# GpSimd's sums of pair 5 ahead of y_diff of pair 2, ScalarE's V of pair 1 and C11 of Y ahead of pair 5's high parts

**Trace summary.** One profiled execution on the slowest core, in us unless ns is written; L12 is line 12 of the kernel. 1 busy time (PEld: TensorE's weight loads), 2 busy tenths in 40 slices (PEclk: granted clock), 3 DMA queues, 4 the chain that ended last, 5 costly groups with the idle time before them and its releaser, 6 DMA issues.

```text
span 140.0 us, 2338 instructions; the slowest of 8 cores (135.3 to 140.0 us)
## 1 busy us (share of the span) xinstructions
PE 124.8 (89%) x763; PEld 112.3 (80%) x763; DVE 108.1 (77%) x240; ACT 83.7 (60%) x209; POOL 81.2 (58%) x94
## 2 busy tenths in 40 slices
PE   6789786999989999919999999999999999999910
PEld 2268455888988999919999999999999999998900
DVE  0086289999999978929689679987965788899871
ACT  0431188853831498062787578669735899879740
POOL 0000001999999749996697996607240646922980
PEclk9999999999999999995999999999999999999997
DMA  2799888720000056004506801441077035044074
GB/s 26 159 280 184 252 321 344 227 85 0 0 0 0 0 165 219 0 0 99 205 0 208 279 2 42 149 151 28 12 196 219 4 123 176 0 158 146 0 298 152
DMA packets 8411, 17.18 MB, mean 123 GB/s; under 512 B 720, under 2 KB 2000, under 8 KB 8400
## 3 DMA queue, kind: packets, MB, share of 16 engines
q1 hardware_dynamic: 7680, 15.73, 36.3%
q10 hardware_dynamic: 720, 1.31, 3.0%
HBM read 12.85 MB, written 4.19 MB: 122 GB/s over the span
## 4 chain that ended last, share of the span: by engine, by line
PE 62%; DMA 10%; DVE 9%; POOL 7%; SPq 3%; ACT 3%; issue 3%; POOLq 1%; ACTq 0%; DVEq 0%
PE banks L426 56%; DMA raw<-in_xt 10%; PE banks L664 5%; DVE xo_lo L1215 4%; SPq L359 2%; POOL wr_lo L1680 2%; POOL xo_lo L1680 2%; DVE v_lo L1215 2%; DVE yt L1218 1%; SPq L328 1%; PE banks L676 1%; POOL wy_lo L1680 1%; POOL raw L1687 1%; POOLq L80 1%; POOL yt L1709 1%
## 5 line engine op out<-in xcount | busy, mean ns | idle before, releaser
L426 PE MATMUL banks<-xo_hi,m_hi 128*128 128x256 f32 (+1 forms) x100 | 30.3, 303 | 1.8 <-DVE m_lo L1215 1.2
L426 PE MATMUL banks<-xo_lo,m_hi 128*128 128x256 f32 (+1 forms) x100 | 30.1, 301 | 0.0
L426 PE MATMUL banks<-xo_hi,m_lo 128*128 128x256 f32 (+1 forms) x100 | 30.1, 301 | 0.0
L426 PE MATMUL banks<-wy_hi,xo_hi 128*128 128x384 f32 (+1 forms) x80 | 26.6, 333 | 3.2 <-DVE wy_lo L1215 3.1
L426 PE MATMUL banks<-wy_hi,xo_lo 128*128 128x384 f32 (+1 forms) x80 | 26.4, 330 | 0.0
L426 PE MATMUL banks<-wy_lo,xo_hi 128*128 128x384 f32 (+1 forms) x80 | 26.3, 329 | 0.0
L426 PEld LDWEIGHTS banks<-xo_hi,m_hi 128*128 128x128 f32 x100 | 19.0, 190 | 3.5 <-issue 2.8
L426 PEld LDWEIGHTS banks<-xo_lo,m_hi 128*128 128x128 f32 x100 | 19.1, 191 | 0.7
L426 PEld LDWEIGHTS banks<-xo_hi,m_lo 128*128 128x128 f32 x100 | 19.1, 191 | 0.7
L426 PEld LDWEIGHTS banks<-wy_hi,xo_hi 128*128 128x128 f32 x80 | 15.2, 190 | 4.0 <-DVE wy_lo L1215 3.3
L1680 POOL TENSOR_TENSOR wy_lo<-yt,wy_hi 128x384 fp32r<-128x384 f32 (+2 forms) x9 | 9.8, 1087 | 12.2 <-ACT wy_hi L865 4.7
(11 more groups left out here) (163 smaller groups left out, 314.2 us busy)
## 6 DMA issues: line engine op xcount, KB each, us to landing
x_in<-in_x SPq DMA_DIRECT2D x8, 512.0 KB, 4.6
raw<-in_xt SPq DMA_DIRECT2D x6, 512.0 KB, 4.6
out_y<-x_in SPq DMA_DIRECT2D x6, 512.0 KB, 3.0
wkt_raw<-in_wkt ACTq DMA_DIRECT2D x4, 256.0 KB, 9.1
wqt_raw<-in_wqt SPq DMA_DIRECT2D x4, 256.0 KB, 8.3
w_raw<-in_w SPq DMA_DIRECT2D x2, 512.0 KB, 14.7
adj_in<-in_adjt SPq DMA_DIRECT2D x8, 128.0 KB, 5.5
out_y<-x_in SPq DMA_DIRECT2D x3, 256.0 KB, 2.1
```

What stands on the lines that cost most here:

```text
L426: last = nc.tensor.matmul(to, lt[:, c, :], rt[:, c, :], start=opens and c == n == 0, stop=c == 1 and n == 2, skip_group_check=not opens)
```

**Timings so far.**

| what | value |
|---|---|
| time, median of 3 (lowest to highest) | 149.15 us (148.82 to 150.92) |
| time of the profiled execution | 141.77 us |
| its span (slowest core, core 4) | 140.0 us |
| spans of all cores | 135.3 to 140.0 us |
| mean granted TensorE clock of core 4 | 0.983 |
| TensorE busy | 124.8 us (89%) |
| VectorE busy | 108.1 us (77%) |
| ScalarE busy | 83.7 us (60%) |
| GpSimd busy | 81.2 us (58%) |

**Reference program.**

```python
output = einsum('bni,io->bno', feature, weight)
q = einsum('bni,io->bno', feature, wq)
k = einsum('bni,io->bno', feature, wk)
alpha = einsum('bno,bmo->bnm', q, k)
alpha = maximum(alpha, 0.0) * (graph != 0)
alpha = softmax(alpha, axis=1)
x = layernorm(x + einsum('bnm,bmo->bno', alpha, output))
# x (128, 128, 512) f32, adj (128, 128, 128) i32, weights (512, 512) f32
```

**Patch.** Two moves of calls in the program order of two engines; no instruction is added, removed or resized. On GpSimd the four sums of pair 5 (`s1_s3`, `s2_s4`) go from behind the low parts of pair 4 to ahead of `y_diff` of pair 2. On ScalarE the copy of the high parts of pair 5's sums S1 to S3 (`x_hi_s123(0, 5)`) goes behind `plain_u_high(1)`, the high part of V of pair 1, and `y_c11(0, 3)`, that of C11 of Y of pair 3.

```diff
@@ -1114,9 +1114,9 @@   (ScalarE)
             y_s1_copy(0, 3)
             y_hi_second_slot(0, 2)
             x_hi_a11(0, 5)
-            x_hi_s123(0, 5)
             plain_u_high(1)
             y_c11(0, 3)
+            x_hi_s123(0, 5)
             x_hi_a2(0, 5)
             y_hi_d_c21(0, 3)
             x_hi_s4(0, 5)
@@ -1810,13 +1810,13 @@   (GpSimd)
             w_low(S2)
             s1_s3(0, 4)
             s2_s4(0, 4)
+            s1_s3(0, 5)
+            s2_s4(0, 5)
             y_diff(0, 2)
             w_low(S3)
             w_low(S4)
             y_lo_first_slot(0, 2)
             x_lo_part(0, 4, S1, S4, 2)
-            s1_s3(0, 5)
-            s2_s4(0, 5)
             y_lo_second_slot(0, 2)
             x_lo_part(0, 4, S4, S4 + 1, 4)
             x_lo_part(0, 5, S1, S4, 2)
```

**Estimate beforehand.** The prediction took TensorE's idle and GpSimd's chain to A12 of pair 2 as the bound at 48 to 72 us: 3.06 - 0.35 = 2.7 us earlier, 2.6 us kept, so 149.15 - 2.6 = 146.5 us, range 145.0 to 148.6.

**Effect.** New time over old: 1.0471, so slower.

| what | before | after |
|---|---|---|
| median of 20 runs (lowest to highest) | 149.99 us (141.52 to 151.43) | 148.96 us (146.44 to 150.51) |
| recorded ratio after to before, 95% interval | | 1.0471 (1.0383 to 1.056) |
| span of the slowest core in the profile | 140.0 us | 147.5 us (core 3) |
| mean granted TensorE clock of that core | 0.983 | 0.821 |

The account below looks back on a forecast made before the run.

Parts of the forecast that it names:

- a gain read at full clock: Whole kernel: 2.6 us should reach the end, as TensorE is nearly without gaps from A12 to 120 us.
- the base: Whole kernel: the time before the change, 149.15 us, from which the prediction took 2.6 us.
- GpSimd's four sums set both waits: Before A11: ScalarE waits 5.41 us for pair 5's sums on GpSimd, and TensorE then idles 3.12 us.
- the cap by x of pair 6: At A12: GpSimd's low part of C12, behind pair 6's load, moves only 2.7 us; TensorE waits 1 to 2 us.
- the slow clock behind the old idle: From A11 to A12: granted clock 0.64 made TensorE reach A12 about 1.8 us later than at full clock.
- the delay of y_diff of pair 2: On GpSimd: sums of 3.06 us fill the 2.71 us idle, delaying y_diff about 0.35 us; later work comes 2.7 us earlier.
- the idle at A11: TensorE before A11: the 3.12 us idle shrinks to about 0.4 us, as ScalarE's copies start earlier.
- The rival: At 49 to 51 us sums slow VectorE, and new waits lower the clock: 149.6 us; no chance of its own given.

**Why the prediction was wrong.**

In what follows A11, S2 and A12 are block products of pair 2, in TensorE's order; A11 is the first product of the steady state. `y_diff` is GpSimd's subtraction on Y of pair 2, and P is the softmax.

**The cause of the outcome.** The recorded 4.7% is the difference between runs with cores that were granted about 0.82 of the clock and runs whose cores all had nearly the full clock, not that of two orders of instructions. It compares 148.60 and 148.16 us with 141.52 and 141.88 us. On two other chips, in 46 runs of the kernel before, every run with a core near 0.82 took 147.8 us or more, and every run without a core under 0.85 144.2 us or less; so the two times near 141.7 us belong to runs without such a core. Within one execution with the change core 3 (0.821) spans 147.5 us and core 5 (0.989) 134.1 us. Side by side on a chip, the change took the kernel from 146.25 to 143.91 us on one (ratio 0.9785, interval 0.9604 to 0.9966), to a ratio of 0.9889 (0.982 to 0.9957) on another, and of 0.9897 (0.9727 to 1.0067) on a third. Where every core had 0.93 or more, 141.9 us became 139.8. Nothing points to the change as the cause of the low clock: of the 20 runs of each kernel in the result, 18 before took 147.9 us or more and all 20 after had a core near 0.82, and on the two other chips such a core stood in 16 of 46 runs before and in 3 of 12 after. What settles how many runs get it is open.

**The step that failed: carrying a gain read at full clock over to the median.** The prediction took 2.6 us off 149.15 us. The 2.6 us had been read from an execution that took 141.77 us, all of whose cores were near 0.98; the median was 149.15. That 7.4 us gap stood in the table, and by the runs on the other chips it means that the timed runs were limited by a core near 0.82, on which TensorE's rate sets nearly all of the time. With the change such a core's chain of waits from 56 to 75 us is TensorE alone (core 3 of the profile after):

```profile
55.99 11.59 PE banks L426 x84
67.58 0.04 issue
67.61 5.83 PE banks L426 x36
73.44 1.58 PE banks L664 x6
```

ScalarE's copy of V of pair 1 now starts at 61.63 us on it, behind a 4.2 us wait for TensorE. The traces also tell how much there was to win. Counted from the start of the low parts of P of pair 0, A11 starts after 13.8 to 13.9 us on all 32 cores profiled with the kernel before, at mean clocks from 0.90 to 0.99: ScalarE's wait for GpSimd's sums set it, not TensorE's rate. With the change it starts after 12.3 to 12.4 us on the 24 cores near the full clock, 1.5 us earlier, but only after 13.2 to 13.4 us on the four cores at 0.82, without a wait, as TensorE's own early products end no sooner. That is 0.5 to 0.6 us earlier, if a core at 0.82 had the same 13.8 to 13.9 us before. This last is an estimate, as no trace of the kernel before has such a core; one of the nearest, core 5 of the first profile of the kernel before on another chip, had 0.81 from 52 us until A11 and still waited 1.44 us (49.28 + 13.81 = 63.09 us). Its A11, and that of core 3 after:

```profile
63.09 0.48 PE L426 MATMUL banks<-wy_hi,xo_hi 128*128 128x384 f32 x1 [1.44 <-DVE wy_lo L1215]
```

```profile
63.82 0.37 PE L426 MATMUL banks<-wy_hi,xo_hi 128*128 128x384 f32 x1
```

So the term of the sum, 2.6 us, was 0.4 to 0.7 us in the spans of the cores that set most runs (146.4 us before; 146.0 and 145.7 us with the change). The median moved 1.0 us, from 149.99 to 148.96, as it does among runs with a core near 0.82 alone: the 18 runs before of 147.9 us or more have a median of 150.0 us. The rest of the miss is the base: 149.15 us was the median of three runs, and that of twenty was 0.84 us higher. Either alone, the 1.6 us missing from the gain or the 0.8 us of the base, would have left the time within the range that ended at 148.6 us.

**Right, at the full clock: GpSimd's four sums set both waits.** The prediction said that ScalarE, and behind it TensorE, waited for the place of pair 5's sums in GpSimd's order. Moving these sums alone took the median from 146.25 to 144.92 us; moving ScalarE's copies alone took the idle away at A11 of pair 2 and gave it back, 3.3 us long, at S2 of Y of pair 4, for a median of 146.81 us.

**Half right, and in part luck: the cap by x of pair 6.** The prediction had TensorE reach A12 up to 4.5 us earlier and then wait 1 to 2 us for GpSimd's low part of C12, which stands behind the load of x of pair 6. In four profiles with the change the wait was 1.4 to 2.4 us on 8 of the 24 cores near the full clock, whose load took 4.4 us or more, and at most 0.44 us on the other 16. On these TensorE itself came only about 3 us earlier: 0.95 us of idle was left at A11 instead of 0.4, the early products themselves ended 0.65 us later behind P's low parts, and the slow clock behind the old idle had cost core 4 1.6 us (8.26 us from A11 to A12 against 6.7) instead of 1.8. So TensorE's part was put too high by 1.5 us, and only the cap kept this error out of the sum. Counted from the start of P's low parts, A12 comes 2.5 us and the end of the span 2.3 us earlier (means of 24 cores before and 20 with the change, on three chips). The loads of cores 5, 4 and 1 of the profile after took 3.32, 4.54 and 5.06 us, and TensorE waited 0.3, 1.7 and 2.1 us at A12. Why some loads take longer isn't shown. From the chain of waits, cores 5, 4 and 1:

```profile
58.63 3.32 DMA raw<-in_xt
```

```profile
59.88 4.54 DMA raw<-in_xt
```

```profile
61.44 5.06 DMA raw<-in_xt
```

**Mis-sized: the delay of y_diff of pair 2.** The prediction said 0.35 us, from the idle of 2.71 us and the 3.06 us of the sums. In fact y_diff still waited 0.26 us for VectorE: the sums were in time, but VectorE, now working beside them, was late. The low parts of P of pair 0 took 0.61 us for two before and 1.36 us after, and y_diff started 1.60 us behind their start before (51.05 - 49.45, core 4) and 2.30 us after (48.89 - 46.59, core 5). So 0.7 us, and 3.06 - 0.7 = 2.4 us, which agrees with the spans of the full-clock cores (137.7 to 135.2 us). That GpSimd's sums are the cause is shown by the two moves apart: with GpSimd's alone the two low parts took 1.35 to 1.36 us on all eight cores, with ScalarE's alone 0.61 to 0.62 us. VectorE before (core 4) and after (core 5):

```profile
49.45 0.61 DVE L1360 SCALAR_TENSOR_TENSOR p_lo<-expd,row_inv,p_hi 128x128 fp32r<-128x128 f32 x2 [0.58 <-ACT p_hi L933]
```

```profile
46.59 1.36 DVE L1360 SCALAR_TENSOR_TENSOR p_lo<-expd,row_inv,p_hi 128x128 fp32r<-128x128 f32 x2 [0.58 <-ACT p_hi L933]
```

The Trainium skill, GPSIMD Engine Reference, Specifications, says that GpSimd shares its SBUF interfaces with VectorE and that they contend where VectorE reads two inputs from SBUF, as this instruction does; the two rows agree. The same holds for the idle at A11, 1.0 us instead of the forecast 0.4: the low part of pair 5's A11 on VectorE, ahead of V of pair 1, took 1.32 us beside GpSimd's low parts against 0.77 us before, 0.55 us more. It too took 1.3 us with GpSimd's move alone and 0.77 us with ScalarE's alone.

**The rival.** It said that the sums would slow VectorE and that the new waits would make the clock fall again, for 149.6 us. The first half happened, at 0.7 us. The second did on 2 of the 24 cores near the full clock, behind waits of 2.1 and 2.2 us at A12. On core 1 of the profile after the granted clock was 1.00 ahead of the 2.1 us wait at A12 and 0.82 and 0.75 in the two stretches from there on, and from A12 to the end of its span it took 69.8 us, where the other three full-clock cores of this profile took 68.2 to 68.3; so this cost 1.5 us of its 140.3. On the core with the longest wait, 2.4 us, the clock stayed at 1.00. Core 1:

```profile
64.00:68.00 4.00, 4.00 (x34) 4.00 (x33) 2.32 (x7) 2.75 (x12) 1.36 (x2) 1.00 0.70 157
68.00:72.00 4.00, 1.88 (x9) 1.71 (x8) 3.26 (x8) 2.98 (x8) 3.92 (x6) 0.82 0.00 0
72.00:76.00 4.00, 4.00 (x20) 3.74 (x19) 2.35 (x7) 2.23 (x5) 2.94 (x4) 0.75 0.57 164
```

**What to carry to other kernels.**

Where the median of the timed runs stands well above the profiled execution (149.15 against 141.77 us here), the gaps in that profile don't belong to the runs that are to be made shorter; put the price of the step down once for the clock of the profile and once for the slower one, and compare kernels by cores of like clock on one chip. Take the base from more than three runs, too (149.15 us from three, 149.99 us from twenty). An engine's idle is filled best by work that the others wait for, but work moved beside VectorE's two-input instructions makes these longer (0.61 to 1.36 us), which can delay the very instruction that ends the idle. A move that only reorders the waiting engine gives the wait back a few instructions on; find the engine whose own work sets the end of it.

**What was not expected of the hardware.**

The granted clock of a core can go to a steady 0.81 at 10 to 12 us and stay for the rest of the execution, here on cores 2, 3, 6 and 7 while 0, 1, 4 and 5 kept 0.98 to 0.99. On one chip cores 4 to 7 were near 0.9 in every run; on two others 36 of 368 cores of the kernel before were near 0.82. A core near 0.82 spans 8.7 us more than one near 0.98 with the kernel before (146.4 against 137.7 us) and 10.5 us more with the change (145.7 against 135.2 us), which fits that with shorter waits more of the time is TensorE's. The clock behind an idle of TensorE was uneven too: behind the same 3.1 us idle of the kernel before it fell to 0.5 to 0.7 in a stretch of 4 us on 22 of 24 cores and stayed at 1.00 on two. The Trainium skill, TensorE: Matmul & The Clock Gate, Seeing it yourself, tells of a peak-current limiter that holds a whole die at 13/16, which is 81.2%, when several of its cores run dense matmuls; the level agrees with the 0.81 here, but in this execution it held pairs of cores and not all four of a die.
